# Normalisations in quarters, turns over two banks, w_in in four pieces, and a new order of the engines

## What was changed

Both normalisations work on quarters (256 tokens) instead of halves: statistics, power, norm, turn, split. The second one has steps of its own (`z_aggr` to `z_turn`). The turns take the two banks of `ps_t` alternately, so a turn waits for the reader of the turn before the last. `w_in` comes in four pieces of 256 KB, laid out piece by piece on the host, each with its own split; `conv_par` is loaded behind the first of them and the second half of x ahead of the other constants. The warming products move (`HEAT`): they stand before the turns and tokens of the first half alone. The last set of expert weights is split in the common order rather than at the start of the expert stage. All places are new, in `PAIR_AT` and `SPLIT_AT` too, which now have rows of their own for the last pairs. The diff is cut: of the table of places only some rows are shown.

```diff
-TURN_WARM = {("turn", 1, 0): 9, ("turn", 1, 1): 12}
+HEAT = {("z_turn", 0, 0): 9, ("z_turn", 0, 1): 12, ("tokens", 0, 0): 6, ("tokens", 0, 1): 6}
...
+    "wi_hi": [[-1497.89, -1495.89, -774.55, -774.51]],
-    "x_hi": [[-515.25], [-49.89]],
+    "x_hi": [[-1496.89, -1495.81], [-122.17, -91.81]],
+    "z_turn": [[73.87, 87.81], [546.99, 547.03]],
-    "own_turn": [[89.48], [299.59]],
+    "own_turn": [[89.26], [568.25]],
-    "h1_l": [[60.46], [612.91]],
+    "h1_l": [[104.49, 104.57], [691.43, 780.74]],
-    "tokens": [[70.97, 71.91], [337.03, 640.96]],
+    "tokens": [[87.77, 87.85], [608.89, 963.74]],
-    "proj": [[-251.23, -249.32, -249.28, -239.57, -233.75, -225.68], [-39.88, -39.28, -25.22, -19.12, -15.82, -12.96], [-26.74, -23.43, -22.98, -14.6, -11.94, -6.18]],
+    "proj": [[-361.55, -352.72, -352.68, -338.37, -81.38, -81.34], [-61.1, -59.66, -35.14, -19.37, -19.33, -2.32], [-26.1, -23.53, -23.02, -14.63, -11.25, -11.21], [-27.17, -23.75, -23.71, -14.85, -12.16, -5.49], [-27.26, -23.39, -20.96, -15.23, -12.08, -8.28]],
-    "sin": [[-48.05, -45.33, -42.92, -41.38, -25.86, -25.05], [-2.33, -1.14, 1.04, 15.31, 16.09, 22.21], [13.12, 17.63, 20.57, 27.02, 28.86, 34.4]],
+    "sin": [[-177.99, -177.95, -175.04, -129.09, -50.33, -37.78], [1.41, 1.49, 1.61, 1.73, 1.85, 2.01], [-24.93, 14.23, 14.31, 31.88, 31.92, 32.83], [8.86, 16.87, 16.91, 28.12, 28.66, 33.97], [7.48, 25.3, 26.76, 26.8, 29.98, 50.47]],
...
-            count = {"qk": PAIRS + 2, "vo": PAIRS + 1}[op[:2]] if table is SPLIT_AT else PAIRS
+            count = PAIRS + 2 if table is SPLIT_AT else PAIRS
             placed += [(at + PAIR_START + PAIR_PERIOD * u, op, k, u)
-                       for u in range(count) for k, at in enumerate(pairs[min(u, len(pairs) - 1)])]
+                       for u in range(count) for k, at in enumerate(pairs[u if u < 3 else 3 if u < 7 else u - 3])]
...
+    def bank(op, k, g):
+
+        return ps_t[:, CONV_TURNS.index((op, k, g)) % 2, :]
...
+        for k in range(2):
+            sp.dma_start(xs[0][:, 2 * k:2 * k + 2, :], x_g[0][:, 2 * k:2 * k + 2, :]).then_inc(x_loaded[k], 16)
+        for m in range(IB):
+            sp.dma_start(wi[:, m], t["w_in_t"][m].rearrange("p (c a n) -> p c a n", c=DC, a=2)).then_inc(wi_loaded[m], 16)
+            if m == 0:
+                sp.dma_start(par[:], t["conv_par"]).then_inc(par_loaded, 16)
+        for k in range(2):
+            sp.dma_start(xs[1][:, 2 * k:2 * k + 2, :], x_g[1][:, 2 * k:2 * k + 2, :]).then_inc(x_loaded[2 + k], 16)
...
+            if op == "wi_hi":
+                act.wait_ge(wi_loaded[k], 16)
+                nc.scalar.activation(wih[:, k], wi[:, k], ACT.Copy).then_inc(wi_hi, 1)
+            elif op == "x_hi":
+                act.wait_ge(turned[0], 2 * g + k + 1)
 
                 wait(act, in_done, 2 * IB * g)
-                nc.scalar.activation(xth[:], ps_t[:], ACT.Copy).then_inc(x_hi, 1)
+                nc.scalar.activation(xth[:, :, 2 * k * P:(2 * k + 2) * P], by_chunk(bank("turn", k, g)), ACT.Copy).then_inc(x_hi, 1)
...
+                dve.wait_ge(x_loaded[2 * g + k], 16)
+                for r in range(2 * k, 2 * k + 2):
+                    nc.vector.bn_stats(stats[0][:, r, :], xs[g][:, r, :]).then_inc(stat_done[0], 1)
+            elif op in ("aggr", "z_aggr"):
+                w = int(op == "z_aggr")
+                dve.wait_ge(stat_done[w], 2 * (2 * g + k + 1))
+                for r in range(2 * k, 2 * k + 2):
+                    ins = nc.vector.bn_aggr(mv[w][:, r, :], stats[w][:, r, :])
+                ins.then_inc(aggr_done[w], 1)
...
+                dve.wait_ge(rstd_done[w], 2 * g + k + 1)
+                wait(dve, turned[w], 2 * (g - 1) + k + 1)
+                for r in range(2 * k, 2 * k + 2):
+                    ins = nc.vector.tensor_scalar(dst[:, r, :], xs[g][:, r, :], mv[w][:, r, 0:1], rstd[w][:, r:r + 1],
                                                   ALU.subtract, ALU.mult)
...
+                dve.wait_ge(wi_hi, k + 1)
+                nc.vector.tensor_tensor(wil[:, k], wi[:, k], wih[:, k], ALU.subtract).then_inc(wi_lo, 1)
...
+                cols = slice(2 * k * P, (2 * k + 2) * P)
+                nc.vector.tensor_tensor(xtl[:, :, cols], by_chunk(bank("turn", k, g)), xth[:, :, cols],
+                                        ALU.subtract).then_inc(x_lo, 1)
...
-                cols = slice(g * HALF, (g + 1) * HALF)
-                for c in range(DC):
-                    dve.wait_ge(h1_f, DC * g + c + 1)
-                    nc.vector.tensor_copy(sh.h1[0][:, c, cols], h1f[:, c, cols]).then_inc(h1_h, 1)
+                dve.wait_ge(h1_f, DC * (2 * g + k + 1))
+                cols = tokens_of(k, g)
+                nc.vector.tensor_copy(sh.h1[0][:, :, cols], h1f[:, :, cols]).then_inc(h1_h, 1)
             elif op == "h1_l":
-                cols = slice(g * HALF, (g + 1) * HALF)
-                dve.wait_ge(h1_h, DC * (g + 1))
+                dve.wait_ge(h1_h, 2 * g + k + 1)
+                cols = tokens_of(k, g)
                 nc.vector.tensor_tensor(sh.h1[1][:, :, cols], h1f[:, :, cols], sh.h1[0][:, :, cols],
...
-            n = CONV_TURNS.index((op, k, g))
-            if n:
-                before, piece, of = CONV_TURNS[n - 1]
-                last, count = {"turn": ((x_lo, 1), (h1_f, DC))[piece], "own_rows": (own_x2, 1), "own_turn": (own_f_done, 1)}[before]
-                pe.wait_ge(last, count * (of + 1))
+            n = CONV_TURNS.index((op, k, g)) - 2
+            if n >= 0:
+                before, piece, of = CONV_TURNS[n]
+                if before == "turn":
+                    pe.wait_ge(x_lo, 2 * of + piece + 1)
+                elif before == "z_turn":
+                    pe.wait_ge(h1_f, DC * (2 * of + piece + 1))
+                elif before == "own_rows":
+                    pe.wait_ge(own_x2, of + 1)
+                else:
+                    pe.wait_ge(own_f_done, of + 1)
...
-            if op == "turn":
+            if op in ("turn", "z_turn"):
+                w = int(op == "z_turn")
                 turn_bank_free(op, k, g)
-                for _ in range(TURN_WARM.get((op, k, g), 0)):
-                    nc.tensor.matmul(ps_t[:, 0, 0:P], sh.ident[:], sh.ident[:], start=True, stop=True)
-                pe.wait_ge(norm_done[k], g + 1)
+                heat(HEAT.get((op, k, g), 0), bank(op, k, g)[:, 0:P])
+                pe.wait_ge(norm_done[w], 2 * g + k + 1)
                 for c in range(DC):
-                    for r in range(TG):
-                        ins = nc.tensor.transpose(ps_t[:, c, r * P:(r + 1) * P], (xn, zn)[k][:, r, c * P:(c + 1) * P],
-                                                  sh.ident[:])
-                    ins.then_inc(turned[k], 1)
+                    for r in range(2):
+                        ins = nc.tensor.transpose(by_chunk(bank(op, k, g))[:, c, r * P:(r + 1) * P],
+                                                  (xn, zn)[w][:, 2 * k + r, c * P:(c + 1) * P], sh.ident[:])
+                ins.then_inc(turned[w], 1)
...
-                    pe.wait_ge(x_hi, g + 1)
-                if i == 0:
-                    pe.wait_ge(wi_hi, 1)
+                    pe.wait_ge(x_hi, 2 * g + 2)
+                if g == 0 and of == 0:
+                    pe.wait_ge(wi_hi, m + 1)
...
-                    for _ in range(6):
-                        nc.tensor.matmul(ps_out[:, k, 0, 0:P], sh.ident[:], sh.ident[:], start=True, stop=True)
-                pe.wait_ge(h1_f, DC * (g + 1))
+                heat(HEAT.get((op, k, g), 0), ps_out[:, k, 0, 0:P])
+                pe.wait_ge(h1_f, DC * (2 * g + k + 1))
...
-        pool.wait_ge(sh.w_done, 2 * (PAIRS - 1))
-        for j in range(2):
-            sh.weights.vo_high(pool, PAIRS + 1, j)
-            sh.weights.vo_low(pool, PAIRS + 1, j)
```

More of the change, by code:

```diff
@@ L99 @@
-    "h1_h": [[27.56], [315.01]],
-    "h1_l": [[60.46], [612.91]],
-    "tokens": [[70.97, 71.91], [337.03, 640.96]],
-    "tok_hi": [[62.82, 94.4], [265.53, 288.76]],
-    "tok_lo": [[29.83, 53.52], [305.12, 361.87]],
+    "wi_hi": [[-1497.89, -1495.89, -774.55, -774.51]],
+    "wi_lo": [[-487.5, -487.46, -439.07, -438.86]],
+    "wo_scale": [[-235.45]],
+    "wo_hi": [[-165.66]],
+    "wo_lo": [[-111.36]],
+    "stat": [[-681.01, -660.45], [-439.02, -436.14]],
+    "aggr": [[-679.5, -655.84], [-325.73, -234.45]],
@@ new lines @@
+    "eps": [[-664.26, -540.72], [-234.41, -234.33]],
+    "power": [[-198.93, -198.89], [-197.04, -197]],
+    "norm": [[-501.34, -501.3], [-196.06, -196.02]],
+    "turn": [[-308.09, -308.05], [-79.52, -79.48]],
+    "x_hi": [[-1496.89, -1495.81], [-122.17, -91.81]],
+    "x_lo": [[-487.54, -460.92], [-158.22, -158.18]],
+    "in": [[-276.13, -276.09, -276.05, -206.4, -206.36, -206.32, -202.52, -159.66], [-32.57, -32.53, -25.62, -25.58, 16.71, 16.75, 16.79, 52.77]],
+    "rows": [[-539.16, -539.08, -533.64, -123.08], [-38.15, -22.82, -1.55, 17.14]],
[4 rows of a table added]
@@ new lines @@
```

(95 more changed lines are left out.)

154 lines of the change are left out of this document (64 added, 90 removed), and 8 rows, old and new, of the table CONV_AT.

## What the kernel has to compute

```python
x = x + conv_layer(layernorm(x))          # x: (2, 1024, 256) f32
x = x + ffn_layer(layernorm(x))

def conv_layer(x):                        # inner width 512, 4 taps
    xi, gate = split(x @ w_in.T)          # w_in: (1024, 256)
    xc = causal_depthwise_conv(xi, conv_w) + conv_b
    return (silu(xc) * D * silu(gate)) @ w_out.T

def ffn_layer(x):                         # 16 heads of 128
    h = x + attention(layernorm(x) * ln1_w + ln1_b)
    return h + moe(layernorm(h) * ln2_w + ln2_b)
```

## The kernel as it stood

| what | value |
| --- | --- |
| time, median of 3 (range) | 327.77 us (327.47 to 328.63) |
| time of the profiled execution | 326.53 us |
| its span (slowest core; all cores 321.3 to 324.3) | 324.3 us |
| busy PE / DVE / ACT / POOL | 285.2 / 227.2 / 196.0 / 191.9 us |
| granted TensorE clock, core 0 | 0.963 |

### Profiler output for the unedited kernel

One profiled execution on the slowest core, in us unless ns is written; L12 is line 12 of the kernel. 1 busy time (PEld: TensorE's weight loads), 2 busy tenths in 40 slices (PEclk: granted clock), 3 DMA queues, 4 the chain that ended last, 5 costly groups with the idle time before them and its releaser, 6 DMA issues.

```text
span 324.3 us, 5032 instructions; the slowest of 8 cores (321.3 to 324.3 us)
## 1 busy us (share of the span) xinstructions
PE 285.2 (88%) x1710; PEld 248.1 (77%) x1710; DVE 227.2 (70%) x468; ACT 196.0 (60%) x363; POOL 191.9 (59%) x199
## 2 busy tenths in 40 slices
PE   8397699688677679989999999999999998888996
PEld 7175597677455568978988888988988986777995
DVE  2566468754977977988787787787797795422575
ACT  1327647513578868877877777777777775322150
POOL 0116826606759587856766766776776775655231
PEclk9769799989899899999999999999999999999999
DMA  5980000000103001020100300300200210111001
GB/s 151 304 256 2 3 0 1 2 0 0 66 2 105 26 2 65 0 100 33 48 19 0 112 22 2 105 24 2 103 29 3 89 42 0 67 65 67 0 0 34
DMA packets 7072, 15.79 MB, mean 49 GB/s; under 512 B 1796, under 2 KB 3848, under 8 KB 6920
## 3 DMA queue, kind: packets, MB, share of 16 engines
q1 hardware_dynamic: 7048, 15.48, 14.7%
HBM read 15.22 MB, written 0.26 MB: 48 GB/s over the span
## 4 chain that ended last, share of the span: by engine, by line
PE 69%; DVE 13%; ACT 9%; issue 5%; DMA 3%; POOL 1%; SPq 0%; ACTq 0%; DVEq 0%
PE b_ps_ring L923 18%; PE b_ps_ring L875 13%; PE b_ps_long L895 7%; PE a_ps_in L600 6%; PE b_ps_t L908 5%; PE a_ps_out L613 4%; PE b_ps_ring L934 3%; ACT b_swp L777 3%; DMA a_wi<-w_in_t_dram 3%; PE b_ps_short L895 3%; DVE b_ps_ring L822 2%; DVE a_ps_in L487 2%; PE c_ps_h L1179 2%; PE b_ps_w L942 1%; PE c_ps_o L1156 1%
## 5 line engine op out<-in xcount | busy, mean ns | idle before, releaser
L777 ACT ACTIVATE b_swp<-b_ps_ring,bias 64x512 f32<-64x512 f32 (+1 forms) x96 | 58.7, 612 | 18.2 <-PE b_ps_ring L875 16.4
L743 POOL TENSOR_TENSOR b_swp<-b_swp,rope 128x512 f32<-128x512 f32 x32 | 42.1, 1315 | 41.7 <-ACT b_swp L777 41.0
L822 DVE SCALAR_TENSOR_TENSOR b_ps_ring<-b_ps_ring,bias,rope 128x512 f32<-128x512 f32 x32 | 24.1, 753 | 9.9 <-ACT b_swp L777 9.9
L829 DVE TENSOR_TENSOR b_ps_ring<-b_ps_ring,b_swp 128x512 f32<-128x512 f32 (+1 forms) x48 | 29.0, 604 | 0.8
L875 PE MATMUL b_ps_ring<-h_h,qk_h 128*128 128x512 f32 x64 | 22.8, 439 | 6.0 <-DVE h_l L525 2.7
L487 DVE SCALAR_TENSOR_TENSOR a_ps_in<-a_xi,a_par,a_ps_in 128x512 f32<-128x512 f32 x24 | 17.6, 750 | 12.9 <-ACT a_ps_in L398 12.2
L207 POOL TENSOR_TENSOR vo_l<-raw_vo,vo_h 128x512 fp32r<-128x512 f32 x20 | 25.8, 1290 | 0.9
L798 ACT ACTIVATE b_both_h<-b_ps_t 128x512 fp32r<-128x512 f32 (+1 forms) x32 | 17.4, 543 | 14.5 <-PE b_ps_t L908 14.4
L198 POOL TENSOR_TENSOR qk_l<-raw_qk,qk_h 128x512 fp32r<-128x512 f32 x20 | 25.7, 1290 | 0.6
L908 PE MATMUL b_ps_t<-ident,b_prob_long 128*128 128x128 f32 x128 | 25.3, 272 | 0.6 <-DVE b_both_l L847 0.6
L839 DVE CUSTOM_DVE_ANT_0 b_ps_long<-b_ps_long,mask 128x1024 f32<-128x1024 f32 x16 | 19.7, 1231 | 7.9 <-PE b_ps_long L895 7.7
(11 more groups left out here) (226 smaller groups left out, 881.4 us busy)
## 6 DMA issues: line engine op xcount, KB each, us to landing
raw_qk<-w_qk_dram SPq DMA_DIRECT2D x10, 512.0 KB, 3.3
raw_vo<-w_vo_dram SPq DMA_DIRECT2D x10, 512.0 KB, 3.3
a_wi<-w_in_t_dram SPq DMA_DIRECT2D x1, 1024.0 KB, 8.7
rope<-rope_dram SPq DMA_DIRECT2D x1, 1024.0 KB, 11.7
a_x<-x_dram SPq DMA_DIRECT2D x2, 256.0 KB, 4.4
a_x<-x_dram SPq DMA_DIRECT2D x1, 512.0 KB, 8.8
a_wo<-w_out_t_dram SPq DMA_DIRECT2D x1, 512.0 KB, 10.9
mask<-mask_dram SPq DMA_DIRECT2D x1, 512.0 KB, 11.9
```

Of the source, the lines that this page charges most:

```text
L743: nc.gpsimd.tensor_tensor(swp[:, k % 2, 0:n], swp[:, k % 2, 0:n], table(1, r), ALU.mult).then_inc(sin_done, 1)
L777: ins = nc.scalar.activation(swp[to, k % 2, 0:n], ring("proj", k, p)[of, 0:n], ACT.Identity, bias=sh.bias[of, int(r < 2), head:head + 1])
L822: nc.vector.scalar_tensor_tensor(out=ps, in0=ps, scalar=sh.bias[:, int(r < 2), head:head + 1], in1=table(0, r), op0=ALU.add, op1=ALU.mult) ...
L829: nc.vector.tensor_tensor(ps, ps, swp[:, k % 2, 0:n], ALU.add).then_inc(added, 1)
```

## Expected

It took TensorE's waits for chains as the limit in the first 87 us, and TensorE itself in the attention. Gains of 4.1 + 5.5 + 1.5 less 1.0, about 10 us, gave 317.7 us, range 310.5 to 325.0 us.

## Timing with the edit

The kernel now needs 3.9% less time.

The changed kernel takes 314.77 us (median of 10 runs) where the kernel before takes 327.75 us: ratio 0.9608, 95% interval 0.9592 to 0.9623, 13.0 us less. The forecast was 317.7 us, 10 us less, in a range of 310.5 to 325.0 us. Some executions of the kernels run at a lower clock on some cores and take several per cent longer; they stay out of the ratios.

A forecast was written before the change was run, and what follows sets the result against it.

The forecast's parts named there:

- The start: Start of the convolution layer: with w_in in quarters, the product needing x's low part starts near 12.2 us, 4.1 us less.
- The seam: Last output product to the projection needing all of h1: quarters cut 16.0 us to 10.5 us, 5.5 us less.
- Two banks take away waits between turns: Turns before the projection needing all of h1: two banks remove waits; counted within the 5.5 us, no size of its own.
- The middle of the layer: Middle of the convolution layer: 1.5 us of gain from earlier data.
- Given back: Convolution layer and first projections: smaller instructions' fixed part and lower clock without warming products before second half's turn, about 1 us lost.
- The attention gives nothing: Attention behind the convolution layer: TensorE is busy 93.16 of 100 us, so little can come; the sum takes nothing.
- the strongest rival: Attention's eight pairs: each loses 1.7 us by a misplaced wait, near 331 us; slower by over 0.3% given 0.12.

## Review

### Why the prediction was right in its total and wrong in its largest reason

Of the 13.0 us, the stretch from the last output product of the convolution layer to the attention's first score gave the most: 5.6 us between the medians of the cores, where the whole span lost 10.9 us. **What carried it is the new order of the engines at that seam, not the quarters.** Two runs show it from both sides, over the 4.9 us that were gained up to the first split key (`b_k_l`, the low part of the first pair's first key). The kernel before with the order at the seam moved alone, no quarters, gained 4.4 of them. The changed kernel with all its quarters, but the tokens made ahead of the first projections on TensorE and split ahead of h1 on VectorE as before, kept only 1.3 of them; its median core's span was 316.20 instead of 311.15 us, and 314.5 instead of 311.1 us on the four cores that kept the full clock at the seam. With the second half's normalisation on VectorE done at once again, the span was only 0.3 us longer. The order moved alone is not the whole seam, however: behind the first split key it lost 2.2 us again, because the tokens' low part now stood ahead of the second key's split, and the kernel took 326.33 us, ratio 0.9953 (0.9923 to 0.9983). In the changed kernel new places for the first pair go with it; their share was not tried alone.

The second cause is that w_in arrives in pieces: with its first copy made to wait for all four pieces the span was 2.6 us longer. The rest was read from rows only.

- *The start: the product that needs x's low part near 12.2 us, 4.1 us less.* Right: 12.61 us over the cores, 3.75 us less. On the slowest cores the copy of the first piece starts at 8.27 instead of 10.91 us. With the first copy waiting for all pieces, 2.0 of the 3.75 us were gone; the other 1.7 us were not tried.
- *The seam: from the last output product to the projection that needs all of h1 in 10.5 instead of 16.0 us, since the first quarter runs under the last product and the last one pays half of each piece.* The size came near (9.5 us) by luck: the reason was wrong, and this is the step that failed. The first quarter's turn stands behind 2.94 us of warming products, so both quarters are turned together; to the last scaled rows of h1 the changed kernel needs 6.80 instead of 7.30 us, 0.5 us less. The other 6.0 us come behind them. In the kernel before VectorE had the tokens' low part ahead of h1's split in its order, waited 3.24 us for the tokens, and began at 83.38 us what was ready at 78.42 us. On GpSimd the first low part of the projection weights came at 80.05 us there, and at 57.33 us in the changed kernel; its share was not tried alone. The kernel before with the order moved alone, no quarters, needs 2.45 us from the scaled rows to the last split, the changed kernel 2.55 us, the kernel before 8.59 us. The forecast counted the pieces of work, such as the 1.93 us of the low part, and not what VectorE did between them.
- *Two banks take away waits between turns.* Not tried alone. On the slowest cores TensorE's waits on the readers of the turns came to 1.2, 1.1 and 0.9 us before; in the changed kernel no such wait is listed, and the largest in front of a turn is 1.0 us, for the rows that it turns.
- *The middle of the layer: 1.5 us from earlier data.* 1.1 us over the cores, 3.8 us between the two slowest cores. The slowest core of the kernel before had a granted clock of 0.61 between 10 and 20 us, a mean of its two levels of 1.2 and 2.4 GHz; TensorE was busy for 2.29 of the 7.6 us from 8.7 to 16.3 us, and the clock stood at the lower level from 12.5 to 22.5 us. A pair of products took 1.05 us at the lower level and 0.62 us at the higher. Warming products in these waits of the kernel before shortened it by 1.8 us in time, ratio 0.9946 (0.9921 to 0.9971), and by 0.8 us over the cores: a minor cause, which the forecast did not name here.
- *Given back: 1.0 us, for the warming products ahead of the second half's turn are gone, and for the fixed part of smaller instructions.* The first reason is misread. The last index of `HEAT` is the half and the one ahead of it the quarter: twelve products still stand there (2.94 us at 65.12 us, 24 records of the trace). The section on the change has the same error. The projection that needs all of h1 runs at 0.70 us a pair where it took 1.03 us, so there was a gain where a loss was put. The fixed part was not tried alone; VectorE's busy time is 227.2 us in both kernels.
- *The attention gives nothing.* As forecast: from the first product with the attention's weights on the tokens to its end 179.4 us before and 178.7 us after, and the expert stage 22.67 and 22.68 us. So the strongest rival, 1.7 us lost in each of eight pairs by a step in the wrong place, did not come about.
- *What such a step costs* the runs showed all the same. The kernel before with TensorE's first projections moved ahead of the tokens, but ScalarE still taking the tokens first, took 328.59 us, ratio 1.0034 (1.0012 to 1.0057), although the projection came 6.3 us earlier.

Between the median core's 10.9 us and the 13.0 us of the times lies mostly the slowest core: its span is 2.2 us above the median before, 0.5 us after.

### What to carry to other kernels

Where engines run fixed orders, read at a seam between stages what the engine did between the moment its input was ready and the moment it began: an idle stretch that ends with an item nobody needs yet was worth more here than shorter pieces. Move such an item on every engine that touches it: here an order changed on some engines alone turned into a wait of 5.17 us on the next one. Then see where the item went, since it has to stand somewhere, and read the gain at its end (here the first score) and not at its beginning: of 4.4 us at the first split key, 2.2 us were lost again behind it. A piece that runs early gains nothing if its consumer stands behind something else, as the first quarter's turn did behind the warming products.

### What the runs showed of the hardware

With the old places of the attention in the changed kernel, the clock granted to all eight cores was 0.81 in most of the time from about 80 to 240 us, and 1.00 from 242 to 320 us. The changed kernel runs the same products in another order, with TensorE busy for 97.26 us from 100 to 200 us on its slowest core, and was granted 1.00 there. Its cores 2 and 3 went to 0.81 as well, from 301 to 311 us, and the other six did not (0.98 to 1.00). What set the 0.81 off was not found.
GpSimd's power takes 1.01 us for 128x4 elements and 0.70 us for 128x2: two quarters take 1.40 us where a half took 1.01 us.
